# Four attention layers in a row: the third and the fourth layer put into one block

### What is the reference?

```python
# L2: attention with mean and deviation, over a masked instance norm of x (16 heads of 16)
attn = softmax(where(kv_mask, (q * scale) @ k, -inf))
mean, ex2 = attn @ v, attn @ (v * v)
std  = sqrt(relu(ex2 - mean * mean))
out  = (masked_instance_norm(x) * std + mean) * mask
# L3: attention over the layer-normed context (16 heads of 32), gated residual
a = layer_norm(audio_kv) * gamma + beta
Q, K, V = hidden @ Wq.T, a @ Wk.T, a @ Wv.T
out = hidden + tanh(gate) * (softmax(where(mask, Q @ K.T * scale, -inf)) @ V) @ Wo.T
# the four in order
x = L0(x, ctx); x = L1(x, ctx); x = L2(x, mask, ctx); x = L3(x, ctx, mask)
```

### What was edited?

`pair_layer` and `head_layer` now return their engines' programs instead of opening a block; `program` puts those of the third and the fourth layer into one block. The fourth layer's work up to its first scores is cut into parts that are called from the third layer's programs at the given places. Its buffers are laid out so that those filled early lie over ones that are free by then. `free_early`, `free_late`, `outputs_in_dram` and `all_free` are the waits for the shared memory. The memset of rows 0 to 95 of `qs` on GpSimd falls away. The first and the second layer are as before.

```diff
 def pair_layer(nc, io, kind, src, dst):
+        def free_early(eng):
+            moved_out(eng, piece_no["v1", BATCHES - 1])
+            for j in range(4):
+                eng.wait_ge(written[j], 48 * BATCHES)
+        def free_late(eng):
+            eng.wait_ge(weighed, LAST)
+            eng.wait_ge(o_moved, OG * BATCHES)
+        def outputs_in_dram(eng):
+            eng.wait_ge(o_out[1], 32 * BATCHES)
+            if l2:
+                eng.wait_ge(gathered[1], 16 * BATCHES)
+        def all_free(eng):
+            eng.wait_ge(stored, 16 * BATCHES)
...
 # SyncE, in the loop over n
                 load_ctx(n + 3)
+                if n == BATCHES - 1:
+                    free_early(sp)
+                    then[0]()
+                if n == BATCHES and l2:
+                    then[1]()
                 if l2:
                     finish(n - 1)
                     residual(n)
...
 # ScalarE
+                    if n == BATCHES and u == 8:
+                        then[0]()
                     if l2 and exists(n - 1) and u == 24:
                         act.wait_ge(clipped, n)
...
 # VectorE
                     if exists(n - 1) and u == 11:
                         dve.wait_ge(compact_in, 16 * n)
                         dve.reciprocal(compact[:, 1, :], compact[:, 0, :]).then_inc(inverted, 1)
+                    if l2 and n == BATCHES and u == 12:
+                        then[0]()
...
 # GpSimd
                 split("k1", n + 2)
+                if n == BATCHES:
+                    then[0]()
                 if exists(b):
                     join(b)
...
 def head_layer(nc, io, kind, src, dst, ctx_stats, before):
+            def loads():
...
+                load_x(0, 0)
+                load_ctx(0, 0)
+                sp.dma_start(wq[:, :, :], io["l3_wq"]).then_inc(weights_in["q"], 16)
...
+            def stacks():
+                free_late(sp)
+                outputs_in_dram(sp)
+                load_x(1, 1)
+                load_ctx(1, 1)
+                sp.dma_start(wo[:, :, :], io["l3_wo"]).then_inc(weights_in["o"], 16)
                 sp.wait_ge(maskf_put, 2)
                 sp.dma_start(mask_scr.rearrange("w b n -> b w n"), maskf[0:BATCHES, :, :]).then_inc(maskf_out, 16)
                 sp.wait_ge(maskf_out, 16)
+                sp.wait_ge(inited[0], 2)
+                stack(None, 0, 0, 0)
+                sp.wait_ge(lo_put, 4)
+                load_x(2, 0)
+                stack(None, 0, 1, 0)
+            def maxima_first():
+                maxima(None, 0, 0)
+                stack(None, 1, 0, 1)
+                sp.wait_ge(v_put, 2)
+                load_ctx(2, 0)
...
 # TensorE
+            free_late(pe)
             pe.wait_ge(consts_in, 16 * NCONST)
...
 # ScalarE
+            def ahead():
+                act.wait_ge(consts_in, 16 * NCONST)
                 act.activation(gate[:, 1:2], gate[:, 0:1], ACT.Tanh).then_inc(gate_put, 1)
+                for k, what in enumerate(FIRST):
+                    piece(None, None, what, 0, k)
+                    if what[0] in "qk":
+                        write_parts(None, 0, what)
...
 # VectorE
+            def ahead():
+                free_late(dve)
+                dve.wait_ge(consts_in, 16 * NCONST)
+                for k, what in enumerate(FIRST):
+                    if what[0] == "a":
+                        norm_ctx(None, 0, int(what[1]), int(what[1]))
...
+                constant_rows(dve, 0)
+                for k, what in enumerate(FIRST):
+                    piece(None, None, what, 0, k)
+                dve.memset(ones[:, :], 1.0).then_inc(ones_set, 1)
...
 # GpSimd
-            for i in range(2):
-                pool.memset(qs[i][0:MASK, :, :].bitcast(F32), 0.0).then_inc(inited[i], 1)
-            constant_rows(pool, 1)
+            def ahead():
+                free_late(pool)
+                outputs_in_dram(pool)
+                constant_rows(pool, 1)
+                pool.wait_ge(inited[1], 2)
...
 def program(nc, io, out):
-            pair_layer(nc, io, "l2", x2, x3)
-        with nc.cleanup_on_exit():
-            head_layer(nc, io, "l3", x3, out, ctx_stats)
+            l2, (_, free_late, outputs_in_dram, all_free) = pair_layer(nc, io, "l2", x2, x3)
+            l3 = head_layer(nc, io, "l3", x3, out, ctx_stats, (free_late, outputs_in_dram))
+            with nc.Block() as block:
+                @block.sync
+                def _(sp):
+                    loads, stacks, maxima_first, rest = l3[0](sp)
+                    l2[0](sp, loads, stacks)
+                    maxima_first()
+                    all_free(sp)
+                    rest()
+                @block.tensor
+                def _(pe):
+                    l2[1](pe)
+                    l3[1](pe)
+                @block.scalar
+                def _(act):
+                    ahead, rest = l3[2](act)
+                    l2[2](act, ahead)
+                    all_free(act)
+                    rest()
+                @block.vector
+                def _(dve):
+                    ahead, rest = l3[3](dve)
+                    l2[3](dve, ahead)
+                    rest()
+                @block.gpsimd
+                def _(pool):
+                    ahead, rest = l3[4](pool)
+                    l2[4](pool, ahead)
+                    rest()
```

More of the change, by code:

```diff
@@ L17, with head_layer @@
 EPS = 1e-5
-def head_layer(nc, io, kind, src, dst, ctx_stats=None):
+def head_layer(nc, io, kind, src, dst, ctx_stats, before):
+    free_late, outputs_in_dram = before
     l0, l2, l3 = (kind == k for k in ("l0", "l2", "l3"))
@@ L74, in head_layer @@
         sem = lambda n: nc.alloc_semaphore(f"{kind}_{n}")
-        wq, wk, wv = (sb(n, [P, KT, OUTW]) for n in ("wq", "wk", "wv"))
[L77 to L106, removed]
+        pT = sb("pT", [P, RU, 4, NT])
+        oT = [sb(f"oT{i}", [P, 4, NT]) for i in range(2)]
+        rinv = sb("rinv", [P, 2, NT])
+        compact = sb("compact", [P, 2, COMPACT])
+        x_res = sb("x_res", [P, 2, 512])
+        ident = sb("ident", [P, P])
+        gam, bet = sb("gam", [P, KT]), sb("bet", [P, KT])
+        gate = sb("gate", [P, 2])
+        mask8 = sb("mask8", [BATCHES, NT], U8)
+        x0, ctx0 = (sb(n, [P, 2, 512]) for n in ("x0", "ctx0"))
+        wq, wk, wv = (sb(n, [P, KT, OUTW]) for n in ("wq", "wk", "wv"))
+        wo = sb("wo", [P, 4, DIM])
+        y = sb("y", [P, 2, 512])
+        ones = sb("ones", [P, 32])
+        sums = sb("sums", [P, SUMS, NT])
+        an = sb("an", [P, 2, DIM])
+        hT = sb("hT", [P, KT, NT])
+        aT = [sb(f"aT{i}", [P, KT, NT]) for i in range(2)]
+        maskf = sb("maskf", [BATCHES, 2, NT])
+        x_in = [x0, sb("x1", [P, 2, 512])]
+        ctx_in = [ctx0, sb("ctx1", [P, 2, 512])]
         hi, lo = sb("hi", [P, HL, 512], F32R), sb("lo", [P, HL, 512], F32R)
@@ L112, in head_layer @@
         max_hi, max_lo = sb("max_hi", [HQ, 2, P], F32R), sb("max_lo", [HQ, 2, P], F32R)
[L113 to L116, removed]
         S, E, G = ([psum(f"{n}{i}") for i in range(2)] for n in "SEG")
@@ L123, in head_layer @@
         bv_in, consts_in, inited, gate_put = sem("bv_in"), sem("consts_in"), [sem(f"inited{i}") for i in range(2)], sem("gate_put")
+        ones_set = sem("ones_set")
         x_loaded, ctx_loaded, stacked = ([sem(f"{n}{i}") for i in range(2)] for n in ("x_loaded", "ctx_loaded", "stacked"))
@@ L224, in constant_rows, with sync @@
             eng.memset(qs[i][MASK:P, :, :].bitcast(F32), 0.0 if l0 else 1.0).then_inc(inited[i], 1)
-        block = c.enter_context(nc.Block())
-        @block.sync
-        def _(sp):
+        def sync(sp):
             def load_x(b, i):
@@ L240, in stack @@
                 if it is None and (m, half) == (1, 0):
-                    sp.wait_ge(inited[1], 4)
+                    sp.wait_ge(inited[1], 2)
                 def key_mask():
@@ L355, in slot @@
                     residual(it, n)
[L357 to L364, removed]
+            def loads():
+                sp.dma_start(mask8[:, :], io["l3_mask"]).then_inc(consts_in, 16)
+                sp.dma_start(ident[:, :], io["ident"]).then_inc(consts_in, 16)
                 sp.dma_start(gam[:, :], io["l3_gam"]).then_inc(consts_in, 16)
@@ L367, in _ @@
                 sp.dma_start(gate[:, 0:1], io["L3_xattn_gate"].rearrange("(o u) -> o u", o=1).to_broadcast([P, 1])).then_inc(consts_in, 16)
[L368 to L377, removed]
+                load_x(0, 0)
+                load_ctx(0, 0)
+                sp.dma_start(wq[:, :, :], io["l3_wq"]).then_inc(weights_in["q"], 16)
+                sp.dma_start(wk[:, :, :], io["l3_wk"]).then_inc(weights_in["k"], 16)
+                sp.dma_start(wv[:, :, :], io["l3_wv"]).then_inc(weights_in["v"], 16)
+            def stacks():
[4 more added lines that the diff above has]
+                sp.dma_start(wo[:, :, :], io["l3_wo"]).then_inc(weights_in["o"], 16)
                 sp.wait_ge(maskf_put, 2)
@@ L380, in _, with rest, tensor @@
                 sp.wait_ge(maskf_out, 16)
```

(138 more changed lines are left out.)

### Where does the old version spend its time?

One profiled execution on the slowest core, in us unless ns is written; L12 is line 12 of the kernel. 1 busy time (PEld: TensorE's weight loads), 2 busy tenths in 40 slices (PEclk: granted clock), 3 DMA queues, 4 the chain that ended last, 5 costly groups with the idle time before them and its releaser, 6 DMA issues. The chain is left out here.

```text
span 4201.4 us, 57424 instructions
## 1 busy us (share of the span) xinstructions
PE 3828.4 (91%) x19776; PEld 2677.1 (64%) x19776; DVE 2248.2 (54%) x4755; ACT 1599.8 (38%) x2985; POOL 790.5 (19%) x441
## 2 busy tenths in 40 slices
PE   7999689999899998989999899998969999748996
PEld 2333278888788886878888788886823333236663
DVE  6777265555655555465555655555356667223331
ACT  3777533223332233133223332233126666613342
POOL 2121121111211112121111211112122332320000
PEclk8999889999999999999999999999979999979998
DMA  7676321010110101110111111110065665256663
GB/s 197 190 201 172 109 66 39 29 45 31 41 45 23 45 28 61 63 63 29 39 45 31 41 35 33 45 38 31 30 185 154 166 165 148 79 150 151 161 162 90
DMA packets 258445, 362.80 MB, mean 86 GB/s; under 512 B 28833, under 2 KB 138689, under 8 KB 257745
## 3 DMA queue, kind: packets, MB, share of 16 engines
q1 hardware_dynamic: 238704, 341.88, 28.9%
q10 hardware_dynamic: 19584, 18.88, 1.4%
HBM read 255.50 MB, written 105.17 MB: 86 GB/s over the span
## 5 line engine op out<-in xcount | busy, mean ns | idle before, releaser
L1378 DVE TENSOR_REDUCE l_nmax<-l_R 128x2 f32<-128x1024 f32 x512 | 608.9, 1220 | 284.4 <-PE l_R L1171 282.1
L2019 ACT ACTIVATE l_probs<-l_S,l_nmax 128x257 f32<-128x257 f32 x512 | 244.0, 477 | 1082.9 <-DVE l_nmax L2206 1080.7
L2104 POOL TENSOR_TENSOR l_w<-l_raw,l_w 128x1024 fp32r<-128x1024 f32 x128 | 305.5, 2388 | 1734.6 <-ACT l_w L2003 1734.6
L1289 ACT ACTIVATE l_pT<-l_R 128x1024 f32<-128x1024 f32 x512 | 509.2, 1025 | 180.4 <-PE l_R L1182 175.8
L2206 DVE TENSOR_REDUCE l_nmax<-l_S 128x1 f32<-128x257 f32 x512 | 214.8, 419 | 248.3 <-PE l_S L1861 245.3
L1861 PE MATMUL l_S<-l_k,l_q 128*128 128x257 f32 x1024 | 305.3, 379 | 2.2 <-DVE l_q L2188 2.2
L1481 PE MATMUL l_G<-l_w,l_ctx_hi 128*128 128x256 f32 x1024 | 305.0, 298 | 0.0
L1481 PE MATMUL l_G<-l_hid_hi,l_w 128*128 128x512 f32 x640 | 277.5, 434 | 20.4 <-DVE l_hid_lo L1689 20.4
L1482 PE MATMUL l_G<-l_w,l_ctx_hi 128*128 128x256 f32 x1024 | 289.1, 282 | 0.0
L1483 PE MATMUL l_G<-l_w,l_ctx_lo 128*128 128x256 f32 x1024 | 288.1, 281 | 0.0
L1171 PE MATMUL l_R<-l_ks,l_qs 48*128 48x512 f32 (+1 forms) x1024 | 235.0, 460 | 51.4 <-DMA l_ks<-l_parts 22.4
(11 more groups left out here) (224 smaller groups left out, 7819.9 us busy)
## 6 DMA issues: line engine op xcount, KB each, us to landing
l_parts<-l_hi SPq DMA_DIRECT2D x128, 256.0 KB, 3.8
l_qs<-l_parts SPq DMA_DIRECT2D x64, 384.0 KB
l_ks<-l_parts SPq DMA_DIRECT2D x64, 384.0 KB
l_parts<-l_lo SPq DMA_DIRECT2D x64, 256.0 KB, 5.7
l_o_rows<-l_oT SPq DMA_DIRECT2D x64, 256.0 KB, 7.6
l_raw<-in_L_xattn_wk_dram SPq DMA_DIRECT2D x32, 512.0 KB
l_raw<-in_L_xattn_wv_dram SPq DMA_DIRECT2D x32, 512.0 KB, 7.2
l_raw<-in_L_xattn_wq_dram SPq DMA_DIRECT2D x32, 512.0 KB, 5.3
```

The source lines that it names most:

```text
L1289: act.activation(pT[:, k % NP, :, :], ring[ring_at["E", n, u] % RING][:, :, :], ACT.Exp, scale=SCALE).then_inc(expd, 1)
L1378: dve.tensor_reduce(nmax[:, hp // 4, hp % 4, :, qt], ring[ring_at["S", n + 1, u] % RING][:, :, :], AX.X, ALU.max, negate=True)\
L2019: act.activation(probs[:, s % 4, :], S[s % 2][:, 0:KEYS], ACT.Exp, bias=nmax[:, s % 4:s % 4 + 1], accum_out=rsum[:, s % 4:s % 4 + 1]).then ...
L2104: pool.tensor_tensor(w[kind][1], r, w[kind][0].bitcast(F32), ALU.subtract).then_inc(w_lo[kind], 1)
```

### How fast was the old version?

| | us |
|---|---|
| time, median of 3 | 4201.46 |
| the profiled execution's own time | 4203.16 |
| its span in the profile | 4201.4 |
| PE busy (share) | 3828.4 (91%) |
| DVE busy | 2248.2 (54%) |
| ACT busy | 1599.8 (38%) |
| POOL busy | 790.5 (19%) |
| granted TensorE clock, mean | 0.955 |
| 3660 to 3680: PE busy, granted clock | 0.00, 0.55 |
| 3680 to 3700: PE busy, granted clock | 0.00, 0.50 |
| 3700 to 3720: PE busy, granted clock | 9.11, 0.50 |
| 3720 to 3740: PE busy, granted clock | 11.46, 0.84 |

### What was predicted before the run?

Nothing feeds TensorE between layers three and four: it waits 47.2 us for layer four's first x. First scores 45 us earlier, less 4 us given back, make 41 us: predicted 4160 us, range 4152 to 4172.

### Faster or slower?

New time over old: 0.9922, so faster.

| | before | after |
|---|---|---|
| time, median us | 4201.63 (4 runs, 4196.14 to 4202.84) | 4169.3 (4 runs, 4157.48 to 4174.62) |
| the profiled execution's own time | 4203.16 | 4174.62 |
| its span | 4201.4 | 4172.8 |
| ratio | | 0.9922, 95% interval 0.9908 to 0.9936 |

The kernel is 32.3 us faster by the medians (0.8%). The prediction was 4160 us with a range of 4152 to 4172.

The account below looks back on a forecast made before the run.

Parts of the forecast that it names:

- Off the path, the loads: Layer four's loads go out during layer three's last full batch, off the path; TensorE can turn x from about 3660 us.
- The chain to the first scores: Layer four's start: context normalised right after the 3665.81 us reciprocal, chain length unchanged, first scores at 3702.0, 45 us earlier.
- What is given back: Layer three's late last store delays ScalarE's copy for batch one; TensorE stalls 0 to 6 us, taken as 4.
- the table load ahead of layer three's roots: ScalarE in layer three's tail: a 1.3 us table load comes before the roots, part of what is given back.
- The way to no gain: Early loads and ScalarE's long block delay layer three's end and the store's release, about 4203 us; chances 0.02 same, 0.02 slower.

### Why was the prediction right, and where a term was off?

**The main cause.** The fourth layer's head, from its loads to its first scores, ran behind the third layer's tail, and TensorE was idle for 47.2 us before the fourth layer's first x arrived. The change lets the two run side by side. Measured from the last reciprocal of layer three, a mark that both traces have, the fourth layer's first scores come 42.6 us earlier and the end of the kernel 30.4 us earlier; the medians differ by 32.3 us (4201.63 to 4169.3). A kernel with one block and early loads, but with every engine finishing layer three first, took 4179.96 us against 4199.8 before, and its trace ends 18.3 us earlier from the same mark. The remaining 12 us are due to the insertion into the last slot. The insertion brings the first scores forward by 23.3 us, and the wait described below gives most of the difference back; with that wait removed the traces end 20.4 and 23.7 us ahead of the kernel without insertion.

**Off the path, the loads: right.** The prediction said that loads issued in layer three's last full batch cost nothing there. TensorE turned the first x at 3662.17 us, 0.74 us after its last product of layer three. From the first memset of layer three to its last reciprocal it is 612.2 us before and 607.5 after, and 604.1 to 615.8 over all traces, so no cost of the loads shows.

**The chain to the first scores, 45 us earlier: nearly right, 42.6.** The prediction took the normalisation of the context to follow the reciprocal, and the chain from there to be as long as before. Both hold once one cost is taken away: with GpSimd's two memsets moved back behind layer three, the first scores came 36.1 us after the mark, and the prediction's own sum says 36.2 (3702.0 less 3665.81). In the changed kernel they came at 38.6, since the two normalisations took 5.34 us instead of 0.98 while those memsets ran. The prediction had not looked at what would run beside the moved instructions; the price was 2.6 us.

**What is given back, 4 us of a range of 0 to 6: the mis-sized term.** The prediction named the right mechanism and missed the size, even by its own bounds. ScalarE runs the fourth layer's pieces first, the last store goes out late and behind 14 stack transfers, and ScalarE waits for it before it copies the turned x of batch one. Counted from the mark, the store was expected to be issued after 34 us and to land after 38 to 44; it was issued after 36.8 (3704.45 us), the slow normalisation being most of the difference, and landed after 49.1 (3716.7 us). It took 12.3 us to land, where such a store takes 3.4 to 3.5 us in the median of either kernel; the prediction had allowed 4 to 10. With layer three's last store put ahead of the second half of the stack transfers, the copy came 8.2 us earlier and the second batch's first scores 9.3 us earlier (9.5 when both kernels were measured again); side by side, that kernel took 4157.75 us and the changed one 4167.06. The ends of the two pairs of traces differ by 8.3 and 11.7 us. The term was about 9 us, not 4.

**A second effect of that stall.** While ScalarE waited, TensorE stood idle for 7.6 us. The granted clock of 3700 to 3720 us was 0.59 in the changed kernel. With the store moved it was 0.75 in the same stretch counted from the mark (3696.7 to 3716.7 us). The first 16 products behind the wait took 5.19 us instead of 3.72. From the copy to the first scores of batch one it is 39.0 us in the changed kernel and 37.9 with the store moved, as before (38.0).

**Not in the prediction: a table load at the first exponential.** The prediction did count the table load ahead of layer three's roots (1.28 us, there as foreseen). It missed the return. In the kernel before, the hyperbolic tangent at the start of layer four loaded a table (3700.59), and the exponentials behind it needed no other. Now the tangent comes ahead of the roots, and the first exponential of layer four waits for a load of its own, 3757.10 to 3758.4 us, at a time when it is wanted. From the first scores of batch one to the first exponential it is 2.60 us instead of 1.32. The Trainium skill, "ScalarE: Activation LUTs", section "Table sets: the hidden batching unit", has the exponential and the tangent in one set and the square root in another; the trace agrees with that, at 1.28 us for each load in the timeline. No kernel was run to take this load alone away, and its effect on the end is not shown: from the first scores of batch one to the start of the last products, the two kernels without it took 400.6 and 401.3 us, and the six traces with it 399.6 to 403.6.

**The sum.** Predicted 45 - 4 = 41 us. Measured from the mark: 42.6 at the first scores; less 8.4 to the copy of batch one; less 1.0 for the slower products behind it; less 0.9 from there to the last products, a difference within the scatter of that stretch; less 1.9 behind the start of those. That leaves 30.4 us, or 32.3 by the medians. The time was inside the range, and near its upper edge, because the terms that were too small or missing all pointed the same way. That it fell inside is owed to the width of the range: the gain was put at 41 us and its interval is 27 to 39, and the profiled execution alone, at 4174.62 us, would have been outside. Measured again, the changed kernel took 4167.06 us against 4203.91, a gain of 36.8.

**The last 1.9 us.** Of these, 1.4 are TensorE's clock: the 16 last products took 10.17 us in the changed kernel and 10.09 when it was measured again, 8.81 before and 8.94 and 8.82 with the store moved. They start behind 18.8 us of idle TensorE (18.3 before), with a granted clock of 0.50 in their first 3 us in every trace; in the next 3 us it was 0.93 before and still 0.50 in both traces of the changed kernel. Why it rose later there is open: the kernel without insertion had been idle for 18.7 us and was at 1.00 in those next 3 us.

**The way to no gain: not met.** The prediction's strongest way to the other side was that the store's release would come as late as layer four's old start. The copy that waits for it came 34.2 us earlier than before, from the mark.

### What carries over to other kernels?

When the head of one stage is put in among the tail of another, write down in which order the merged queue issues its transfers, and put the one that an engine waits for ahead of those that are wanted later; here one store moved up by eight transfers was worth about 9 us, a quarter of what the whole change brought (9.3 of 36.8 us, measured side by side). Then look, for each moved instruction, at what now runs beside it: two memsets on GpSimd left the context's normalisation at 0.98 us in the old order and stretched it to 5.34 in the new. Where single executions scatter as widely as the effect, compare traces from a mark that both have.

### What did the runs show of the hardware?

**VectorE and GpSimd hold each other up, by whole instructions.** Two `tensor_scalar` of 128x512 in fp32, SBUF to SBUF, took 0.90 and 0.91 us as a pair with GpSimd idle, and 5.34, 5.40, 5.43 and 5.50 us in the four traces where GpSimd cleared two tiles of 32x4096 meanwhile. In the changed kernel the pair ended at 3673.43 us, and the second memset (3669.35, 3.79 us) at 3673.14. Beside a `tensor_tensor` of 128x1024 on GpSimd, in the kernel without insertion, the pair took 3.03 us. A `RECIPROCAL` of 128x64 during the first memset took its usual 0.55 us. The kernel before has it in both directions, in the timeline at the start of layer four:

```profile
3707.60 3.51 POOL L223 MEMSET l_ks<- 32x4096 f32 x1
...
3709.28 1.97 DVE L723 CAST l_maskf<-l_mask 8x256 f32<-8x256 uint8 x1
...
3711.05 4.76 POOL L224 MEMSET l_qs<- 32x4096 f32 x1
...
3711.37 0.98 DVE L635 TENSOR_SCALAR l_an<-l_ctx,ctx_stats 128x512 f32<-128x512 f32 x2
```

The cast of 8x256 took 1.97 us (0.27 in the changed kernel) and ended at 3711.25, as the memset ahead of it did at 3711.11. The next memset was then the one to wait: it took 4.76 us where the same one took 3.51 alone, and the pair on VectorE only 0.98. The Trainium skill, "SBUF — State Buffer", section "Who interferes with whom", says that `tensor_scalar` and `cast` can enter a mode that takes the port pair shared with GpSimd, and that the one that comes later is blocked until the other's whole instruction is done. The trace agrees for both.

**A store behind other transfers of its queue.** 512 KB from SBUF to DRAM landed 3.4 to 3.5 us after issue in the median, at most 5.2 us after it behind 7 stack transfers issued 4 to 8 us earlier, and 12.3 us after it behind two such groups of 7 and a load, the last of them issued just ahead (12.3 and 12.5 us in two more traces with that order).

**The scatter.** Executions of one kernel, measured together, lay 3 to 17 us apart, and the unchanged part ahead of layer three already differed by 11.6 us between traces. No cause was looked for.
